# The experts' output layer with its operands exchanged

### Which function is being tuned?

```python
shared = jax.nn.silu(X @ sW1 + sb1) @ sW2 + sb2
logits = jnp.einsum('btd,ed->bte', X, routing_W) + expert_bias
activation = jnp.sqrt(jax.nn.softplus(logits))
top_vals, top_idx = jax.lax.top_k(activation, K)          # K = 2 of E = 8
combine = jnp.sum(jax.nn.one_hot(top_idx, E, dtype=X.dtype) * top_vals[..., None], axis=-2)
hdn = jax.nn.silu(jnp.einsum('nd,edh->enh', Xf, rW1) + rb1[:, None, :])
y = jnp.einsum('enh,ehd->end', hdn, rW2) + rb2[:, None, :]
routed = jnp.einsum('ne,end->nd', cf, y).reshape(B, T, d)
...
x = x + s * _silu(shared + routed)                        # s: output of the attention
```

### What does the change do?

In the output product `w_out` becomes the stationary operand and 512 tokens of `hidden` move; the bias goes in with `b_out` stationary and `weightT` moving. The result now has the 128 features on the partitions and tokens along the free axis, so after Silu four f32 transposes on TensorE (`turn_gate`) bring the gate of each chunk back into a bank of PSUM, where VectorE reads it. The spreads of chunk c alternate with the output products of chunk c - 1. The turned weights of the four chunks lie in four banks instead of one; ScalarE makes the bf16 copy only, and VectorE makes the f32 copy, all four after the first chunk's products.

```diff
--- before.py
+++ after.py
@@ -1463,10 +1463,11 @@
         gate = sb("gate", [P, 2, CH])
 
         ps_r = psum("ps_r", [P, CH])
-        ps_t = psum("ps_t", [1 + PARTS * E, CH])
+        ps_t = psum("ps_t", [P, CH])
         ps_h = [psum(f"ps_h{b}", [P, CH]) for b in range(2)]
         ps_w = [psum(f"ps_w{b}", [P, CH]) for b in range(2)]
         ps_y = [psum(f"ps_y{b}", [P, CH]) for b in range(2)]
+        ps_weightT = [ps_t, ps_r, ps_h[0], ps_h[1]]
 
         set_up = sem("set_up")
         routed = sem("routed")
@@ -1477,12 +1478,14 @@
         weighed = sem("weighed")
         w_turned = sem("w_turned")
         weightT_ready = sem("weightT_ready")
+        weightT_bf_ready = sem("weightT_bf_ready")
         hid_made = sem("hid_made")
         activated = sem("activated")
         spread_made = sem("spread_made")
         hid_weighed = sem("hid_weighed")
         mixed = sem("mixed")
         gated = sem("gated")
+        gate_turned = sem("gate_turned")
         multiplied = sem("multiplied")
         result = sem("result")
         stored = sem("stored")
@@ -1523,38 +1526,60 @@
             pe.wait_ge(weighed, 1)
             pe.wait_ge(set_up, 2)
             for c in range(NC):
-                if c:
-                    pe.wait_ge(weightT_ready, 2 * c)
+                if c == 2:
+                    pe.wait_ge(activated, NC * GROUPS)
                 for i in range(TPC):
-                    mm = nc.tensor.matmul(ps_t[:, i * P:(i + 1) * P], parts[:, c * TPC + i, :], mem.ident_bf[:, :],
-                                          start=(i == 0), stop=(i == TPC - 1), skip_group_check=True)
+                    mm = nc.tensor.matmul(ps_weightT[c][0:1 + PARTS * E, i * P:(i + 1) * P], parts[:, c * TPC + i, :],
+                                          mem.ident_bf[:, :], start=(i == 0), stop=(i == TPC - 1),
+                                          skip_group_check=True)
                 mm.then_inc(w_turned, 1)
 
-            def mix(c):
-                pe.wait_ge(hid_weighed, PAIRS * (c + 1))
+            def spread_weight(c, g):
+                p = c * PAIRS + g
+                if g == 0:
+                    pe.wait_ge(weightT_bf_ready, c + 1)
+                if p >= 2:
+                    pe.wait_ge(hid_weighed, p - 1)
+                nc.tensor.matmul(ps_w[p % 2][:, :], spread[:, g, :], weightT_bf[:, c * CH:(c + 1) * CH],
+                                 start=True, stop=True).then_inc(spread_made, 1)
+
+            def mix(c, g):
+                k = P if g < PAIRS else EH
+                if g == 0 and c >= 2:
+                    pe.wait_ge(gated, c - 1)
+                if g < PAIRS:
+                    pe.wait_ge(hid_weighed, PAIRS * c + g + 1)
+                nc.tensor.matmul(ps_y[c % 2][:, :], w_out[0:k, g, :], hidden[0:k, c, g, :],
+                                 start=(g == 0), stop=False)
+
+            def mix_bias(c):
+                pe.wait_ge(weightT_ready, c + 1)
+                nc.tensor.matmul(ps_y[c % 2][:, :], b_out[:, :], weightT[:, c * CH:(c + 1) * CH],
+                                 start=False, stop=True).then_inc(mixed, 1)
+
+            def turn_gate(c):
+                pe.wait_ge(gated, c + 1)
                 if c >= 2:
-                    pe.wait_ge(gated, c - 1)
+                    pe.wait_ge(multiplied, c - 1)
+                else:
+                    pe.wait_ge(weightT_ready, NC)
                 for i in range(TPC):
                     col = slice(i * P, (i + 1) * P)
-                    for g in range(GROUPS):
-                        k = P if g < PAIRS else EH
-                        nc.tensor.matmul(ps_y[c % 2][:, col], hidden[0:k, c, g, col], w_out[0:k, g, :],
-                                         start=(i == 0 and g == 0), stop=False, skip_group_check=True)
-                    mm = nc.tensor.matmul(ps_y[c % 2][:, col], weightT[:, c * CH + i * P:c * CH + (i + 1) * P],
-                                          b_out[:, :], start=False, stop=True, skip_group_check=True)
-                mm.then_inc(mixed, 1)
-
-            for c in range(NC):
-                pe.wait_ge(weightT_ready, 2 * (c + 1))
+                    mm = nc.tensor.transpose(ps_h[c % 2][:, col], gate[:, c % 2, col], mem.ident[:, :])
+                mm.then_inc(gate_turned, 1)
+
+            for c in range(NC + 1):
                 for g in range(PAIRS):
-                    p = c * PAIRS + g
-                    if p >= 2:
-                        pe.wait_ge(hid_weighed, p - 1)
-                    nc.tensor.matmul(ps_w[p % 2][:, :], spread[:, g, :], weightT_bf[:, c * CH:(c + 1) * CH],
-                                     start=True, stop=True).then_inc(spread_made, 1)
+                    if c < NC:
+                        spread_weight(c, g)
+                    if c:
+                        mix(c - 1, g)
                 if c:
-                    mix(c - 1)
-            mix(NC - 1)
+                    mix(c - 1, PAIRS)
+                    mix_bias(c - 1)
+                if c >= 2:
+                    turn_gate(c - 2)
+            turn_gate(NC - 1)
 
         @block.scalar
         def _(act):
@@ -1573,12 +1598,12 @@
                                          bias=b_in[0:k, g:g + 1]).then_inc(activated, 1)
             for c in range(NC):
                 act.wait_ge(w_turned, c + 1)
-                for dst in (weightT_bf, weightT):
-                    nc.scalar.activation(dst[:, c * CH:(c + 1) * CH], ps_t[:, :], ACT.Copy).then_inc(weightT_ready, 1)
+                nc.scalar.activation(weightT_bf[:, c * CH:(c + 1) * CH], ps_weightT[c][0:1 + PARTS * E, :],
+                                     ACT.Copy).then_inc(weightT_bf_ready, 1)
             for c in range(NC):
                 act.wait_ge(mixed, c + 1)
                 if c >= 2:
-                    act.wait_ge(multiplied, c - 1)
+                    act.wait_ge(gate_turned, c - 1)
                 nc.scalar.activation(gate[:, c % 2, :], ps_y[c % 2][:, :], ACT.Silu).then_inc(gated, 1)
 
         @block.vector
@@ -1638,8 +1663,8 @@
 
             def finish(c):
                 t = slice(c * TPC, (c + 1) * TPC)
-                dve.wait_ge(gated, c + 1)
-                nc.vector.tensor_tensor(s[:, t, :], s[:, t, :], gate[:, c % 2, :].rearrange("p (i d) -> p i d", d=D),
+                dve.wait_ge(gate_turned, c + 1)
+                nc.vector.tensor_tensor(s[:, t, :], s[:, t, :], ps_h[c % 2][:, :].rearrange("p (i d) -> p i d", d=D),
                                         ALU.mult).then_inc(multiplied, 1)
                 dve.wait_ge(multiplied, c + 1)
                 nc.vector.tensor_tensor(x[:, t, :], x[:, t, :], s[:, t, :], ALU.add).then_inc(result, 1)
@@ -1651,6 +1676,11 @@
                     dve.wait_ge(spread_made, p + 1)
                     nc.vector.tensor_tensor(hidden[:, c, g, :], hidden[:, c, g, :], ps_w[p % 2][:, :],
                                             ALU.mult).then_inc(hid_weighed, 1)
+                if c == 0:
+                    for n in range(NC):
+                        dve.wait_ge(weightT_bf_ready, n + 1)
+                        nc.vector.tensor_copy(weightT[:, n * CH:(n + 1) * CH],
+                                              ps_weightT[n][0:1 + PARTS * E, :]).then_inc(weightT_ready, 1)
                 if c >= 2:
                     finish(c - 2)
             finish(NC - 2)
```

### What does the profiler show before the change?

One profiled execution on the slowest core, in us unless ns is written; L12 is line 12 of the kernel. 1 busy time (PEld: TensorE's weight loads), 2 busy tenths in 40 slices (PEclk: granted clock), 3 DMA queues, 4 the chain that ended last, 5 costly groups with the idle time before them and its releaser, 6 DMA issues. The chain is left out here.

```text
span 1937.1 us, 58036 instructions
## 1 busy us (share of the span) xinstructions
PE 1713.7 (88%) x23064; PEld 1088.1 (56%) x23064; DVE 1419.4 (73%) x2880; ACT 1283.1 (66%) x2917; POOL 848.3 (44%) x1296
## 2 busy tenths in 40 slices
PE   3799999999999997599967899665999999999788
PEld 2266666666666664366644566442455555555546
DVE  5699999999999993477754776555788888887231
ACT  3288888888888885277742777422677777778230
POOL 2034443444434444455532555311376666766210
PEclk9599999999999998799988999886899999999875
DMA  3000000000000001311100111002000000000100
GB/s 116 27 15 22 20 15 15 15 15 16 24 16 15 15 3 43 112 25 24 28 12 3 25 27 28 15 1 113 24 19 28 28 28 18 26 28 3 38 0 22
DMA packets 30064, 51.46 MB, mean 27 GB/s; under 512 B 13184, under 2 KB 16754, under 8 KB 29316
## 3 DMA queue, kind: packets, MB, share of 16 engines
q1 hardware_dynamic: 29828, 48.16, 7.6%
HBM read 29.14 MB, written 9.44 MB: 20 GB/s over the span
## 5 line engine op out<-in xcount | busy, mean ns | idle before, releaser
L417 DVE TENSOR_REDUCE mix_part_max<-mix_ps_max 128x1 f32<-128x512 f32 (+3 forms) x1664 | 984.7, 652 | 147.5 <-PE mix_ps_max L304 94.1
L392 ACT ACTIVATE mix_probs<-mix_ps_exp 128x512 f32<-128x512 f32 (+3 forms) x1664 | 830.3, 580 | 173.4 <-PE mix_ps_exp L332 125.6
L304 PE MATMUL mix_ps_max<-mix_KS,mix_QS 72*32 72x512 bf16 (+2 forms) x6656 | 764.3, 380 | 36.4 <-DMA mix_KS<-k_parts 32.7
L332 PE MATMUL mix_ps_exp<-mix_QS,mix_KS 75*32 75x512 bf16 (+3 forms) x6656 | 741.2, 373 | 17.6 <-DMA mix_QS<-mix_m_rows 17.0
L359 PE MATMUL mix_ps_out<-mix_probs,mix_v_head 128*32 128x512 f32 (+3 forms) x3328 | 474.5, 572 | 1.2 <-ACT mix_probs L392 0.9
L304 PEld LDWEIGHTS mix_ps_max<-mix_KS,mix_QS 72*32 72x32 bf16 x6656 | 283.9, 97 | 266.9 <-DVE mix_part_max L417 117.5
L332 PEld LDWEIGHTS mix_ps_exp<-mix_QS,mix_KS 75*32 75x32 bf16 x6656 | 308.2, 98 | 168.4 <-issue 81.8
L235 POOL CAST mix_m_cols<-mix_neg_max 128x4 bf16<-128x4 f32 x128 | 23.8, 186 | 517.4 <-DVE mix_neg_max L423 516.2
L254 POOL TENSOR_TENSOR mix_halves<-mix_outs,mix_lower 64x512 f32<-64x512 f32 x128 | 163.3, 1275 | 10.2
L258 POOL TENSOR_TENSOR heads_out<-mix_halves,mix_lower 32x512 f32<-32x512 f32 x128 | 162.8, 1272 | 10.2
L359 PEld LDWEIGHTS mix_ps_out<-mix_probs,mix_v_head 128*32 128x32 f32 x3328 | 152.2, 111 | 21.7 <-issue 3.4
(11 more groups left out here) (195 smaller groups left out, 2178.6 us busy)
## 6 DMA issues: line engine op xcount, KB each, us to landing
mix_QS<-q_parts SPq DMA_DIRECT2D x96, 96.0 KB
mix_KS<-k_parts SPq DMA_DIRECT2D x96, 96.0 KB
local_v_shift<-local_v SPq DMA_DIRECT2D x62, 128.0 KB, 2.2
mix_QS<-mix_m_rows SPq DMA_DIRECT2D x384, 1.0 KB
q_parts<-proj_parts SPq DMA_DIRECT2D x6, 512.0 KB, 2.7
k_parts<-proj_parts SPq DMA_DIRECT2D x6, 512.0 KB, 3.3
wqkv<-in_wqkv SPq DMA_DIRECT2D x1, 1536.0 KB
xn_kept<-xn SPq DMA_DIRECT2D x1, 1024.0 KB, 4.8
```

What stands on the lines that cost most here:

```text
L304: mm = nc.tensor.matmul(out[r, 0:n], QS[0:ROWS, s, i * P + r.start:i * P + r.stop], KS[0:ROWS, s, key0:key0 + n], start=True, stop=not masked)
L332: mm = nc.tensor.matmul(out[r, 0:n], KS[0:KROWS, s, kb * P + r.start:kb * P + r.stop], QS[0:KROWS, s, c * CH + first * P:(c + 1) * CH], st ...
L392: nc.scalar.activation(probs[:, b % PROB_SLOTS, j, first * P:CH], ps_exp[unit_at[u] % EXP_SLOTS][:, 0:(TPC - first) * P], ACT.Exp, scale=S ...
L417: nc.vector.tensor_reduce(part_max[:, g % 2, j, part:part + 1], ps_max[k % MAX_SLOTS][:, 0:n], AX.X, ALU.max).then_inc(max_taken, 1)
```

### What were the times without the change?

| what | before |
|---|---|
| median of three runs | 1944.31 us |
| profiled execution, its own time | 1938.88 us |
| profiled execution, span | 1937.1 us |
| mean granted TensorE clock over the span | 0.928 |
| busy: TensorE products | 1713.7 us (88%) |
| busy: VectorE, ScalarE, GpSimd | 1419.4, 1283.1, 848.3 us |
| experts' input products (L1520) begin | at 1841.36 us |
| first spread (L1553) begins | at 1865.99 us |
| last output product ends | at 1931.67 us |
| last sum on VectorE (L1645) ends | at 1933.74 us |

### Faster or slower?

Change in run time: -1.5%.

The kernel after took 1913.09 us (median of four runs, 1908.20 to 1916.54), the kernel before 1942.82 us beside it (1938.84 to 1944.33). The ratio is 0.985 with a 95% interval of 0.9833 to 0.9868: faster by 29.7 us, or 1.5%.

What follows compares the result with a forecast made beforehand. TensorE alone was taken to bound the last stretch. Products -31.7, spreads -3.7 and -3.5, copies +1.3, gate +2.2, tail +2.0 and low clock +1.5 sum to -31.9 us, giving 1912 us, range 1902 to 1927.

Steps and rivals of the forecast that it cites:

- TensorE alone sets the end: Last stretch, after the experts' input products: waits run through turning of weights, spreads and products without a gap.
- The products become cheap because 512 columns move, at full clock 0.98 us each: Output products: 16 blocks at 55.3 us become 24 products over 512 columns at 23.6 us, 31.7 us less.
- The new stream is like the former: Output products: will get full clock like the input products, which got it within 4 us, unlike the 128-column stream.
- The low clock at the stream's beginning, 1.5 us: Start of the output stream: 1.5 us added while the clock is still low.
- Half clock as the other way out, 1932 us: Output products if clock stays 0.50: about 1.7 us each, 41 us for 24, kernel ending near 1932 us.
- Spreads sooner by 3.7 us, and cheaper by 3.5: Spreads: begin some 3.7 us sooner through four banks; full clock saves 0.3 of 0.55 us each, about 3.5 us.
- VectorE's four copies hold up a spread, 1.3 us: Spreads: the four copies on VectorE hold up a spread once, adding 1.3 us.
- Turning the gate 2.2 us, tail 2 us: Output stream: gate transposes add 2.2 us; at the tail two chunks' turns and VectorE's last four operations add 2 us.

Runs made afterwards that it cites:

- the lull filled: Changed kernel plus two f32 products of 512 columns, results unused, among the first chunk's spreads, where TensorE waits for VectorE: 1909.69 us, ratio 0.9834.

### Why the prediction came out right, and one of its reasons did not

The main cause of the measured outcome is the order of the output products, and the clock that TensorE is granted in that order. Exchanging the two loops of the kernel before and nothing else gave 1911.71 us, as fast as the whole change with 1913.09 us (before: 1940.05 and 1942.82 us beside them). The reverse, the new operands in the old order, left the output stretch (last input product to last sum) at 69.5 us, against 73.2 before and 44.6 after.

The words used below: a chunk is 512 tokens, a block 128. A spread is the small bf16 product (25 rows) that lays a pair of experts' routing weights over 128 rows. The rows of a product are the length over which it sums: 128 for a pair of experts, 64 for the shared expert, 25 for the bias. The old order finishes one block before it begins the next; the new one takes all four blocks (or their 512 tokens at once) through one group of hidden units before the next group.

How the order does it. In the old order the six products of each block work on 128, 64 and 25 rows, so the row count changes three times a block, 48 times in all. In the new one it changes three times a chunk, besides the changes that the spreads make. Two costs fit the measured groups; call a the cost of a 128-column product and b that of a change among these row counts. At half clock four products and one change took 2.00 us, six products and three changes 3.45 us, so a = 0.425 and b = 0.30 us. At full clock 24 products and three changes took 5.93 us, six and three 1.91 us, so a = 0.223 and b = 0.19 us; four and one are then 1.08 us, and 1.09 was measured. By these two costs, as an estimate:
- at half clock a chunk in the new order costs 24 x 0.425 + 3 x 0.30 = 11.1 us, four chunks 44.4 us, and the old order 16 x 3.45 = 55.2 us: 11 us by the order itself, of which the changed kernel has 8, as the spreads between its products add three changes to each of the first three chunks (3 x 12.0 + 11.1 = 47.1 us);
- at full clock the new order costs 4 x 5.93 = 23.7 us and the old one 16 x 1.91 = 30.6 us. The clock is the larger part, worth 21 us in the new order and 25 in the old when it is there for the whole stream. The change had it for about the second half: of the 23.8 us that its products gave, some 8 are then the order's own and some 16 the clock's.

That these changes of rows expose a weight load is read from the trace. In the kernel before, PEld ran through the eight load records of a block's 128-row products without a gap, and sat idle for 0.22 us ahead of the loads after each change:

```profile
1891.20 1.78 PEld L1541 LDWEIGHTS moe_ps_y<-w_out,moe_hidden 128*128 128x128 f32 x8 [0.22 <-issue]
1893.20 0.50 PEld L1541 LDWEIGHTS moe_ps_y<-w_out,moe_hidden 64*128 64x128 f32 x2 [0.22 <-issue]
1893.93 0.49 PEld L1543 LDWEIGHTS moe_ps_y<-b_out,moe_weightT 25*128 25x128 f32 x2 [0.23 <-issue]
```

Not every change of rows costs this. The feed-forward stage of the same kernel issues its output products in the old order too, blocks outside, with 128, 128 and 85 rows in turn. One chunk of them, the loads of 1279.4 to 1282.1 us and the window (stretch, length, busy us of PE, PEld, DVE, ACT, POOL, PEclk, DMA share, GB/s):

```profile
L1248 PEld LDWEIGHTS ff_ps<-w,ff_hidden 128*128 128x128 f32 x16 | 2.1, 191 | 0.0
L1248 PEld LDWEIGHTS ff_ps<-w,ff_hidden 85*128 85x128 f32 x8 | 1.2, 191 | 0.0
1279.45:1282.13 2.68, 2.68 (x27) 2.68 (x25) 0.75 (x1) 1.11 (x2) 0.00 (x0) 1.00 0.00 0
```

No load waited, and the 12 products took 2.68 us, 0.223 us each: the same a, and no b, although the rows change twice a block. So b belongs to the steps among 128, 64 and 25 rows.

The Trainium skill, "TensorE: Matmul & The Clock Gate", section "The mechanism", says in its list of what overlaps that weight loads overlap running products only when the row group differs; the paragraph ahead of that list also names loads into a background weight buffer. The trace of these f32 products does not agree with the list: in the old stream PEld was busy 8.07 us of a window of 10 in which PE was busy 10.00 us (the ends of products are modelled), most of those loads were for the same 128 rows as the product that ran, and the loads that did not overlap were those after a change of rows. The measurement decides.

Why the old order is so slow to get the clock is not shown. In three kernels with that order (the one before, the same with only the weights' turn in four banks, and the one with the new operands) the granted clock stayed at 0.50 for 48 us or more of the output stream, with TensorE's products busy 88 to 100% of each window; with the loops exchanged it was at 1.00 after 4 us. Windows of the kernel before:

```profile
1875.00:1880.00 5.00, 5.00 (x20) 4.33 (x20) 0.00 (x0) 0.00 (x0) 0.00 (x0) 0.50 0.00 0
1880.00:1890.00 10.00, 9.57 (x32) 6.32 (x31) 3.86 (x6) 0.60 (x1) 0.00 (x0) 0.50 0.01 2
...
1900.00:1910.00 10.00, 9.58 (x31) 6.42 (x30) 3.86 (x6) 0.60 (x1) 0.00 (x0) 0.50 0.09 26
...
1920.00:1930.00 10.00, 10.00 (x36) 8.13 (x36) 0.00 (x0) 0.00 (x0) 0.00 (x0) 0.50 0.09 26
```

Exchanging the loops changes more than the rows' order: one slice of `w_out` then serves four products in a row, and a product no longer adds into the columns of PSUM that the one before it wrote. No run tells these three apart for the clock. The feed-forward stream has the old order's form and ran at 1.00, but for 2.7 us at a time and at 1.00 already. Nor is a busy engine at half clock peculiar to mixed row counts: from 60 to 70 us of the kernel before, TensorE was busy 9.81 of 10 us at 0.50 with attention products all of 72 rows. The Trainium skill, same page, section "What's actually happening", says that throttled is the default and that activity releases it. The recoveries after 3 and 4 us agree with that; the 60 us at 0.50 in the kernel before show that a busy engine alone was not enough here.

Point by point:
- **"TensorE alone sets the end"**: right. The chain of waits after is TensorE's from the last input product on, but for ScalarE's 0.7 us and VectorE's 1.5 us ahead of and among the first spreads, and the tail.
- **The products become cheap because 512 columns move, at full clock 0.98 us each**: the step that failed is the ground for it, "the stream of 128-column products never did [get the full clock] ... The new stream is like the former". The number was near (1.05 us at full clock), the reason wrong: that the change put the products into a better order as well was luck. With the pieces cut to 128 columns the stretch took 45.2 us, and with 128 columns and the old operands in the new order 44.5 us. Two streams were compared that differed in columns, in operand and in order, and the difference was put down to the columns. The rows to raise the doubt were there: a block cost 2.73 us for five products and 0.73 for one, 0.55 against 0.73 each, and that one had as many columns as the others and only fewer rows.
- **The low clock at the stream's beginning, 1.5 us**: mis-sized. It lasted 17 us and cost about 8: the products took 31.4 us where the same ones at full clock take 24.5 us (18 at 1.055 us, and 5.54 us for the last chunk's six, which no spread parts), and five spreads 0.2 us more each. With the lull filled the clock never fell and the stretch was 6.1 us shorter. The clock took so long to return with the small spreads between the products: with the spreads issued ahead it was back after 3 us, though it fell again later.
- **Half clock as the other way out, 1932 us**: it did not come, but half of the stream ran so, at 2.0 us a product and not 1.7.
- **Spreads sooner by 3.7 us, and cheaper by 3.5**: 4.0 us sooner (1.38 us after the last input product instead of 5.41), and 3.2 us in all for the rest, of which 2.7 lie ahead of the first product, as only the first chunk's spreads now stand there.
- **VectorE's four copies hold up a spread, 1.3 us**: nothing. At half clock the products alongside took long enough to hide them. In the run with the lull filled, at full clock, they did show, as 2.2 us of VectorE's copies on the chain.
- **Turning the gate 2.2 us, tail 2 us**: 1.2 and 1.3 us. The forecast took two records for a transpose, as for other f32 products, and so 0.27 us each. A transpose leaves one: the 64 records of 8.5 us that it went by, in the gather stage, are 64 transposes, 0.13 us each or 0.53 for four, and four took 0.59 us here.

Put together: products, with their low clock, -23.8 us where -30.2 was forecast; the start of the stretch and the spreads -7.2 for -7.2; copies, turns and tail +2.5 for +5.5. That makes -28.5 us in the stretch for a forecast of -31.9, and -29.7 us in the medians. That the time came within 1.1 us of the forecast 1912 is luck in part: the products fell 6.4 us short, the added terms came 3.0 us smaller, and the kernel before, run beside it, was 1.5 us faster than the 1944.31 us that the forecast started from.

### What carries over to other kernels?

Before turning a product round, look at the order in which products with different numbers of rows follow one another, read from the weight loads whether the steps cost anything, and if they do, put equal ones together: here two exchanged loops gave 28 us. The rest of the change added nothing net: it brought the first output product 6.7 us nearer, and the low clock among its alternated products, the turns of the gate and the longer tail took as much back (the products took 31.4 us, 27.3 with the loops alone exchanged). The exchanged loops with the four banks, or with the lull filled, were not run. A TensorE that is nearly always busy can still be at half clock, so read the granted clock of the stretch, and try whether filling a lull ahead of a long stream costs less than the low clock after it. When two streams are compared for their clock, list all in which they differ; one kernel that changes only one of these settles it.

### What did the runs show that was not expected?

- A stream of f32 products with row counts of 128, 64 and 25 in turn ran at a granted clock of 0.50 for 60 us, with TensorE busy over 93% of every window; the same products sorted by row count were at 1.00 after 4 us.
- Steps among 128, 64 and 25 rows left the weight loads idle for 0.22 us each; steps between 128 and 85 rows, in the feed-forward stage, left no gap.
- Moving 512 columns past one loaded weight and moving 4 x 128 past the same weight loaded four times cost nearly the same, 1.05 and 1.09 us at full clock, 2.01 and 2.00 at half.
- Two products of 1.05 us, useless in themselves, made the stretch 6.1 us shorter.
